# A four-block megakernel: first attention stage rebuilt and unrolled, GpSimd adds the rotary products, and work moved across three stage seams

### What is the reference?

```python
# block 0: causal attention, 32 query heads, 8 key/value heads of width 8, rotary embedding
out_r = x_r * cos - x_i * sin
out_i = x_r * sin + x_i * cos
...
# block 1: mixture of experts, 8 experts of width 640, top 2, plus two shared experts
# block 2: RWKV6 time mixing, 4 heads of width 64
# block 3: mixture of experts, 16 experts of width 176, top 2, plus a shared expert
def _layernorm(x, axis=-1, eps=1e-05):
    m = jnp.mean(x, axis=axis, keepdims=True)
    v = jnp.var(x, axis=axis, keepdims=True)
    return (x - m) / jnp.sqrt(v + eps)
```

### Which lines change?

Seven things change together.

1. The blocks of loads, masks and layer-norm statistics are gone. The first batch of x is loaded first, then the identity, the projection weights, the rotary tables and the rest of x, in the block of the projections; statistics are taken batch by batch between its tiles. A mask that nothing reads is dropped.
2. The loop of the projections is unrolled. GpSimd adds the cosine and sine products; ScalarE writes the first and second bf16 part, VectorE makes both remainders, the second straight into the third part. VectorE makes the first remainder of a pair one turn later and the third part two turns later.
3. TensorE turns pair U+1 and then projects pair U, in place of pair U+1.
4. In both shared-expert blocks the last batch is unrolled, and the row indices are made after its first chunk, ahead of its other chunks.
5. The first batch of the first layer's routed sums, with its statistics, is made at the end of the routed block and no longer in the RWKV block.
6. In the RWKV block the first two small weights are loaded first and waited for by themselves; the paired loads of batches 1 to 3 follow all small weights.
7. The square root for batches 1 to 3 comes later in ScalarE's order.

```diff
@@ -163,149 +163,214 @@
 def attention_projections(nc, X, W, consts, ln, heads, values):
...
         sb, ps, sem = shop.sb, shop.ps, shop.sem
+        stats = sb("stats", [P, TILES, 6])
+        veps = sb("veps", [P, TILES])
+        root = sb("root", [P, TILES])
+        mask32 = sb("mask32", [P, P])
         xn = sb("xn", [P, ST, D])
         xT = sb("xT", [P, ST, D])
-        rope_tmp = sb("rope_tmp", [P, ST, 2, NX])
+        turned = sb("turned", [P, ST, 2, NX])
         qk = sb("qk", [P, ST, NX])
...
         bank_p = [ps(f"bank_p{i}", [P, S]) for i in range(ST)]
-        names = ["xn_made", "xT_psum", "xT_made", "qkv_psum", "rope_made", "v_made", "split_made", "last_made"]
...
+        @block.sync
+        def _(sp):
+            sp.dma_start(X[:, 0:ST, :], W["x_view"][0]).then_inc(ln["loaded"][0], 16)
+            sp.dma_start(ident[:], W["c_ident"]).then_inc(s["ident_loaded"], 16)
+            sp.dma_start(W["wqkv"][:], W["wqkv_src"]).then_inc(W["attn_loaded"], 16)
+            sp.dma_start(cos[:], W["c_cos"]).then_inc(s["tables_loaded"], 16)
+            sp.dma_start(sin[:], W["c_sin"]).then_inc(s["tables_loaded"], 16)
+            for b in range(1, B):
+                sp.dma_start(X[:, ST * b:ST * (b + 1), :], W["x_view"][b]).then_inc(ln["loaded"][b], 16)
+            sp.dma_start(mask32[:], W["c_maskq"]).then_inc(s["mask_loaded"], 16)
+            sp.dma_start(W["wo"][:], W["wo_src"]).then_inc(s["wo_loaded"], 16)
+            sp.wait_ge(s["wo_loaded"], 16)
         @block.gpsimd
         def _(pool):
-            pool.memset(values[:], 0.0).then_inc(columns, 1)
-            pool.wait_ge(columns, 1)
-            pool.memset(values[:, :, :, HD:HD + 1], 1.0).then_inc(columns, 1)
-        ROPE, SPLIT = 4, 4
...
-            def normalise(b, half):
-                for t in (2 * half, 2 * half + 1):
-                    T = ST * b + t
-                    after(dve, s["xT_psum"], T - ST + 1)
-                    dve.tensor_scalar(xn[:, t, :], pick(X, T), mean_var[:, bass.ds(T, 1), 0],
-                                      rstd[:, bass.ds(T, 1)], ALU.subtract, ALU.mult).then_inc(s["xn_made"], 1)
...
-                        op.then_inc(s["rope_made"], 1)
-                for q, t in two:
-                    dve.wait_ge(s["rope_made"], UP + 2 * ROPE * U + 5 + q)
-                    dve.tensor_tensor(qk[:, t, :], rope_tmp[:, t, 0, :], rope_tmp[:, t, 1, :],
-                                      ALU.add).then_inc(s["rope_made"], 1)
-                for i in range(SPLIT):
-                    k = i // 2
-                    for q, t in two:
-                        if i == 0:
-                            dve.wait_ge(s["rope_made"], UP + 2 * ROPE * U + 7 + q)
-                        else:
-                            dve.wait_ge(s["split_made"], UP + 2 * SPLIT * U + 2 * i - 1 + q)
-                        x = by_head(qk[:, t, :] if k == 0 else rest[:, t, 0, :])
-                        if i % 2 == 0:
-                            dve.tensor_copy(part_of(b, t, k), x).then_inc(s["split_made"], 1)
-                        else:
...
-                                              ALU.subtract).then_inc(s["split_made"], 1)
-            pairs(dve, normalise, rotate_and_split)
+            def statistics(b):
+                mine = range(ST * b, ST * (b + 1))
+                dve.wait_ge(ln["loaded"][b], 16)
+                for T in mine:
+                    dve.bn_stats(stats[:, T, :], X[:, T, :]).then_inc(s["stats_made"], 1)
+                for T in mine:
+                    dve.wait_ge(s["stats_made"], T + 1)
+                    dve.bn_aggr(mean_var[:, T, :], stats[:, T, :]).then_inc(s["aggr_made"], 1)
+                dve.wait_ge(s["aggr_made"], ST * (b + 1))
+                dve.tensor_scalar(veps[:, ST * b:ST * (b + 1)], mean_var[:, ST * b:ST * (b + 1), 1], LN_EPS, None,
+                                  ALU.add).then_inc(s["veps_made"], 1)
+            def normalise(U):
+                b, half = divmod(U, 2)
+                if half == 0:
+                    dve.wait_ge(s["root_made"], b + 1)
+                    dve.reciprocal(rstd[:, ST * b:ST * (b + 1)], root[:, ST * b:ST * (b + 1)]).then_inc(s["rstd_made"], 1)
+                    dve.wait_ge(s["rstd_made"], b + 1)
+                for T, t in tiles(U):
+                    free(dve, s["xT_psum"], T - ST + 1)
+                    dve.tensor_scalar(xn[:, t, :], X[:, T, :], mean_var[:, T, 0:1], rstd[:, T:T + 1], ALU.subtract,
+                                      ALU.mult).then_inc(s["xn_made"], 1)
+            def rotate(U):
+                if U == 0:
+                    dve.wait_ge(s["tables_loaded"], 32)
+                for T, t in tiles(U):
+                    dve.wait_ge(s["qkv_psum"], T + 1)
+                    free(dve, s["qk_made"], T - ST + 1)
+                    x = bank_p[t][:, 0:NX]
+                    dve.tensor_tensor(turned[:, t, 0, :], x, cos[:, t, :], ALU.mult).then_inc(s["rot_made"], 1)
+                    for i in range(2):
+                        crossed, pair, sn = (a.rearrange("p (n two) -> p two n", two=2)
+                                             for a in (turned[:, t, 1, :], x, sin[:, t, :]))
+                        dve.tensor_tensor(crossed[:, i, :], pair[:, 1 - i, :], sn[:, i, :],
+                                          ALU.mult).then_inc(s["rot_made"], 1)
+            def first_rest(U):
+                for T, t in tiles(U):
+                    dve.wait_ge(s["p0_made"], T + 1)
+                    free(dve, s["p2_made"], T - ST + 1)
+                    dve.tensor_tensor(by_head(rest[:, t, :]), by_head(qk[:, t, :]), part_of(T, 0),
+                                      ALU.subtract).then_inc(s["rest_made"], 1)
+            def last_part(U):
+                for T, t in tiles(U):
+                    dve.wait_ge(s["p1_made"], T + 1)
+                    dve.tensor_tensor(part_of(T, 2), by_head(rest[:, t, :]), part_of(T, 1),
+                                      ALU.subtract).then_inc(s["p2_made"], 1)
+            statistics(0)
+            normalise(0)
+            for U in range(UNITS2 + 2):
+                if U + 1 < UNITS2:
+                    if (U + 1) % 2 == 0:
...
+                    if (U + 1) % 2 == 0:
+                        normalise(U + 1)
+                    else:
+                        normalise(U + 1)
+                        if U // 2 + 1 < B:
+                            statistics(U // 2 + 1)
+                if U < UNITS2:
+                    rotate(U)
+                if U == 1:
+                    dve.wait_ge(s["mask_loaded"], 16)
+                    dve.tensor_copy(consts["identb"][:], ident[:]).then_inc(s["masks_made"], 1)
+                    dve.tensor_copy(consts["maskq"][:], mask32[:]).then_inc(s["masks_made"], 1)
+                if 0 <= U - 1 < UNITS2:
+                    first_rest(U - 1)
+                if 0 <= U - 2 < UNITS2:
+                    last_part(U - 2)
+            dve.wait_ge(s["masks_made"], 2)
+            dve.wait_ge(s["p2_made"], TILES)
...
+            def xT_out(U):
+                for T, t in tiles(U):
+                    act.wait_ge(s["xT_psum"], T + 1)
+                    free(act, s["qkv_psum"], T - ST + 1)
                     act.activation(xT[:, t, :], bank_x[t][:, 0:D], ACT.Copy).then_inc(s["xT_made"], 1)
...
+            def values_out(U):
+                for T, t in tiles(U):
+                    act.wait_ge(s["rot_made"], 3 * (T + 1))
+                    act.activation(vals[:, T // ST, :, T % ST, :],
+                                   bank_p[t][:, NX:NX + NKV * HD].rearrange("p (h c) -> p h c", c=HD),
                                    ACT.Copy).then_inc(s["v_made"], 1)
+            def part_out(U, k):
+                for T, t in tiles(U):
+                    act.wait_ge(s[("qk_made", "rest_made")[k]], T + 1)
+                    act.activation(part_of(T, k), by_head((qk, rest)[k][:, t, :]),
+                                   ACT.Copy).then_inc(s[("p0_made", "p1_made")[k]], 1)
+            root_of(0)
+            act.wait_ge(s["columns"], 2)
+            xT_out(0)
+            for U in range(UNITS2 + 1):
+                if U + 1 < UNITS2:
+                    xT_out(U + 1)
+                    if (U + 1) % 2 == 1 and U // 2 + 1 < B:
+                        root_of(U // 2 + 1)
+                if U < UNITS2:
+                    part_out(U, 0)
+                    values_out(U)
+                if U:
+                    part_out(U - 1, 1)
         @block.tensor
         def _(pe):
-            pe.wait_ge(W["attn_loaded"], 16 * W["attn_loads"])
...
+            def turn_rows(U):
+                for T, t in tiles(U):
+                    pe.wait_ge(s["xn_made"], T + 1)
+                    free(pe, s["xT_made"], T - ST + 1)
                     for c in range(DC):
                         mm = pe.transpose(bank_x[t][:, c * P:(c + 1) * P], xn[:, t, c * P:(c + 1) * P], ident[:])
                     mm.then_inc(s["xT_psum"], 1)
```

(171 more changed lines are left out.)

120 lines of the change are left out of this document (22 added, 98 removed).

### What does the profiler show before the change?

One profiled execution on the slowest core, in us unless ns is written; L12 is line 12 of the kernel. 1 busy time (PEld: TensorE's weight loads), 2 busy tenths in 40 slices (PEclk: granted clock), 3 DMA queues, 4 the chain that ended last, 5 costly groups with the idle time before them and its releaser, 6 DMA issues. The chain is left out here.

```text
span 1617.8 us, 22496 instructions
## 1 busy us (share of the span) xinstructions
PE 1356.6 (84%) x6952; PEld 848.3 (52%) x6953; DVE 745.6 (46%) x1755; ACT 480.0 (30%) x1010; POOL 471.6 (29%) x619
## 2 busy tenths in 40 slices
PE   4499999998699999699999984888888766869992
PEld 2255555553446654466666651555555553436661
DVE  7667777773441111022222226476767665312224
ACT  2337677775211011012122111312131202013332
POOL 1013333332006000122222212233333311625773
PEclk9769999999999999899999996899999978989996
DMA  3122222210290000211111108000000004202235
GB/s 104 30 52 59 63 55 60 53 47 3 94 403 4 0 0 0 68 33 36 36 39 33 39 23 302 2 1 1 1 1 1 0 1 126 47 16 79 95 94 179
DMA packets 48267, 92.08 MB, mean 57 GB/s; under 512 B 12700, under 2 KB 25180, under 8 KB 46044
## 3 DMA queue, kind: packets, MB, share of 16 engines
q1 hardware_dynamic: 37884, 68.50, 13.4%
q0 software_dynamic: 10304, 22.59, 4.7%
HBM read 69.09 MB, written 21.97 MB: 56 GB/s over the span
## 5 line engine op out<-in xcount | busy, mean ns | idle before, releaser
L458 DVE TENSOR_REDUCE attn_neg<-attn_bank_s 128x1 f32<-128x384 f32 (+3 forms) x352 | 206.0, 636 | 89.5 <-PE attn_bank_s L531 82.4
L486 ACT ACTIVATE attn_PT<-attn_bank_e 128x512 f32<-128x512 f32 (+1 forms) x352 | 180.9, 564 | 93.6 <-PE attn_bank_e L545 80.9
L1224 PE MATMUL m0r_gu<-m0w_up,m0r_xgT 128*128 x468 | 175.7, 525 | 0.0
L529 PE MATMUL attn_bank_s<-attn_KT,attn_QT 72*128 72x384 bf16 (+3 forms) x512 | 144.2, 317 | 5.9 <-DMA attn_KT<-attn_q 5.9
L1010 PE MATMUL m0s_gu<-m0s_XT,m_w_shared_gu 128*128 (+1 forms) x320 | 140.5, 600 | 3.7 <-DMA m_w_shared_d<-m_shared_d 3.7
L687 POOL DMA_INDIRECT m_xg<-m_xn,m_token x86 | 82.8, 963 | 200.7 <-DVE m_token L942 164.0
L545 PE MATMUL attn_bank_e<-attn_QT,attn_KT 75*128 75x256 bf16 (+3 forms) x512 | 129.5, 307 | 1.7 <-DMA attn_QT<-attn_m 1.1
L1224 PEld LDWEIGHTS m0r_gu<-m0w_up,m0r_xgT 128*128 128x128 f32 x468 | 86.6, 192 | 77.7 <-issue 75.7
L426 POOL TENSOR_SCALAR_AFFINE_SELECT attn_PT<-attn_PT 128x512 f32<-128x512 f32 x128 | 81.4, 636 | 152.0 <-ACT attn_PT L486 152.0
L1184 DVE TENSOR_TENSOR m0r_h<-m0r_silu,m0r_gu 128x640 f32<-128x640 f32 x39 | 32.0, 821 | 186.7 <-ACT m0r_silu L1151 186.7
L531 PE MATMUL attn_bank_s<-maskq,identb 128*128 128x128 bf16 x512 | 104.3, 228 | 0.0
(11 more groups left out here) (308 smaller groups left out, 2327.0 us busy)
## 6 DMA issues: line engine op xcount, KB each, us to landing
m0w_up<-m_up SPq DMA_DIRECT2D x8, 1280.0 KB, 17.3
attn_QT<-attn_q SPq DMA_DIRECT2D x48, 192.0 KB
m1w_up<-m_up SPq DMA_DIRECT2D x4, 1408.0 KB, 15.0
m1r_pair<-m_y SPq DMA_DIRECT2D x16, 256.0 KB, 4.1
attn_q<-attn_SQ SPq DMA_DIRECT2D x16, 240.0 KB, 2.4
m_w_down_early<-m_down SPq DMA_DIRECT2D x4, 768.0 KB, 27.0
m_w_down_early<-m_down SPq DMA_DIRECT2D x4, 704.0 KB
m_w_shared_gu<-m_shared_gu SPq DMA_DIRECT2D x2, 1280.0 KB, 7.2
```

Source lines behind the costliest of these rows:

```text
L458: dve.tensor_reduce(neg[:, g % 2].rearrange("p (a i) -> p a i", i=ST)[:, a0:a1, i], by_head(bank_s[at % BANKS_S], a1 - a0, (i + 1) * P), A ...
L486: act.activation(PT[:, (ST * g + j) % PTS, a0 * width:a1 * width], bank_e[at % BANKS_E][:, 0:(a1 - a0) * width], ACT.Exp, scale=SCALE).the ...
L529: pe.matmul(bank[:, at0:at0 + width], QT[0:STACK, m % RING, a, half, i * P:(i + 1) * P], KT[0:STACK, m % RING, half, 0:width], start=True, ...
L1224: mm = pe.matmul(gu[:, i, 0:n], xgT[:, u % 2, c * P:(c + 1) * P], W["up"][:, bass.ds(e, 1), c, col:col + n].rearrange("p a n -> p (a n)"), ...
```

### How long did it take before?

| | us |
|---|---|
| median of 3 runs | 1620.63 (1619.4 to 1621.54) |
| the profiled execution | 1619.5, span 1617.8 |
| granted TensorE clock, mean | 0.924 of full speed |
| TensorE busy | 1356.6 (84%) |
| VectorE busy | 745.6 (46%) |
| first normalised tile of the projections starts | 14.67 |
| VectorE busy in the stretch 30 to 60 | 30.00 |
| VectorE idle, TensorE busy in the stretch 70 to 80 | 0.00 busy; 2.91 busy |
| last shared-expert matmul ends to first routed one, first layer | 664.5 to 675.9 |
| last routed matmul ends to first mixing matmul of RWKV | 964.2 to 995.0 |

### Faster or slower?

Change in run time: -0.59%.

The changed kernel takes 1609.84 us (median of 4 runs, 1607.33 to 1611.13) beside 1621.09 us for the kernel before; the ratio is 0.9941, 95% interval 0.9927 to 0.9956. The profiled execution took 1608.61 us, span 1606.9, mean granted TensorE clock 0.924 as before.

A forecast was written before the change was run, and what follows sets the result against it. The prediction took VectorE as the limit in the projections, with waits between it and TensorE in the new order. Its terms, 4 + 5.4 + 4.8 - 9, made 5.2 us gained: 1615.4 us, range 1605 to 1625.

The forecast's parts named there:

- 5.4 and 4.8 us at the seams: Shared-to-routed seams of both expert layers: gathers no longer follow the last sum, gaining 5.4 us and, in the second layer, 4.8.
- the projection stage gains 4 us: Projections at the kernel's start: rotation starts near 15 us, stage ends at 64.5; 4 us gained, range 8 gained to 3 lost.
- The 6.6: Projections: with VectorE waiting for TensorE in the new order, each pair of tiles takes 6.6 us or more, as before.
- the 5.2 us of a pair at VectorE's own pace: Projections: 0.44 and 0.55 us per tile off VectorE leave about 5.2 us per pair; not expected, would give 1605 us.
- its way to a bad end: Projections: TensorE's idle gaps cost its clock; pairs take 8 us, stage ends 8 late, 1627 us; over 0.2% slower: chance 0.16.
- 9 us lost at the RWKV seam: Routed-to-RWKV seam: GpSimd's 7.1 us of memsets exposed, second loads queue; first mixing matmul from 995.0 to about 1004, 9 lost.

### Why was the prediction right in its range, and where its steps missed?

**The main cause of the measured 0.6% is the two shared-to-routed seams,** the stretches from the last sum of the shared experts to TensorE's first instruction in the routed ones. The change makes the row indices of the routed experts behind the first chunk of the last batch, so the four GpSimd gathers, and GpSimd's wait behind them, no longer stand between the last sum and the end of the block. With this part alone the kernel took 1602.3 us, ratio 0.990; with this part alone undone the changed kernel took 1623.4 us in place of 1609.8. The traces give 8.3 and 8.4 us. By these two comparisons the rest of the change together costs 4 to 6.5 us.

**The step "5.4 and 4.8 us at the seams" was mis-sized: 10.2 foreseen, 16.7 measured.** It counted only how long the gathers ran behind the last sum (5.4 us in the second layer too, so its 4.8 was misread) and held the end of the block itself to cost the same either way. It doesn't. Where four indirect DMAs had just been issued, the next block's first matmul came 5.4 to 5.5 us behind the end of the last issue in the first layer and 4.4 us in the second; where GpSimd had been idle, it came 2.5 and 1.4 us behind the last sum. With the gathers moved across the end of the block, so that the last was issued 1.1 us behind the last sum, the first seam was 6.5 us long, where a fixed price of the block's end would have made 3.6. The difference is the DRAIN with which GpSimd ends its part of a block: in all eight traces it ended 3.2 to 3.4 us behind the end of the last gather's issue in both layers, and in the seams where the gathers came late, the engines met only then. It isn't only a wait for the gathered rows, whose last packet was through 1.8 us before the DRAIN ended; what fills those 1.8 us stays open.

**The step "the projection stage gains 4 us" was wrong in sign: it lost 5.5.** The reason for not crediting VectorE's saved work was right: TensorE now turns pair U+1, which VectorE has only just normalised, before it projects pair U, which VectorE needs next, so the two engines take turns. But a pair was put at 6.6 us, "as before", and five of the seven steps from one pair's rotation to the next took 7.6 to 9.6 us (the first 5.6, the last 4.4). The 6.6 was no gain to begin with: before the change such a step took 5.7 us in five of seven cases, not the 6.7 that come of dividing the stage from its first normalised tile by eight.

```profile
34.99 0.88 DVE L226 TENSOR_TENSOR proj_rope_tmp<-proj_bank_p,cos 128x320 f32<-128x320 f32 x2
...
40.76 0.89 DVE L226 TENSOR_TENSOR proj_rope_tmp<-proj_bank_p,cos 128x320 f32<-128x320 f32 x2
...
46.49 0.88 DVE L226 TENSOR_TENSOR proj_rope_tmp<-proj_bank_p,cos 128x320 f32<-128x320 f32 x2
```

So the foreseen gain came only from rotation that starts earlier (at 13.7 us in place of 22.6), and the longer pairs used it up. Nor do its terms give the 5.2 us of a pair at VectorE's own pace: 6.7 less two tiles of 0.44 and 0.55 is 4.7.

Two things had no price in the 6.6 us. One is TensorE's clock: it now idled 3.1 to 3.9 us ahead of the turns of most pairs, and its granted clock was 0.76 to 0.84 of full speed in each 10 us between 20 and 70, where before the change it had been 0.83 to 1.00; the eight projection matmuls of a pair took 3.5 to 4.4 us in all pairs but the last, where with TensorE's old order they took 2.85 in six of eight. The other is that GpSimd's sum slows VectorE: the first remainders took 775 ns in the mean in place of 480 (1.14 to 1.15 us in the seven that ran beside most of a sum), and 485 with the sum moved back. The prediction named this as its way to a bad end, with pairs of 8 us and a stage that ends 8 us late, but gave it as a rival and not as the centre. With only TensorE's old order put back into the changed kernel, VectorE's wait for the projection fell from 18.7 to 0.0 us and the kernel took 1586.2 us, ratio 0.979: the order alone is worth 23.6 us, more than all the change brought.

The Trainium skill says, in "GPSIMD Engine Reference", section 8 (Key points), that GpSimd shares its SBUF interfaces with VectorE and contends with VectorE instructions "in a 2-port perf mode or with two SBUF inputs". The trace agrees: the first remainder, with two SBUF inputs, took 775 ns in the mean; the cosine product, which reads one input from PSUM, took 490 ns against 481. The same section says that VectorE is about twice as fast for elementwise work: here the sum took 930 ns on GpSimd and 483 ns on VectorE.

**The step "9 us lost at the RWKV seam" had the right sign and cause and was too large: 5.4.** Here the first batch's loads and sums had moved ahead of the end of the routed block, to shorten the way into RWKV. The memsets on GpSimd did come into the open (VectorE waited 8.9 us from its last instruction of the block before to the end of them), and the second batch's loads did queue (4.2 us more). But the block began at 978.3 and not at 984.3. Before the change the loads stood behind the end of the block, 7.6 us behind the end of the last scatter's issue, of which GpSimd's DRAIN took 6.1. Now they began 1.6 us behind it and the DRAIN ran beside them, so the block's end came 1.8 us behind VectorE's last instruction. It is the same mis-sized end of a block as at the other seams.

**A term was missing: RWKV itself became 4.7 us shorter.** ScalarE's square root for the later batches had made the decay wait for VectorE's sums; TensorE idled 3.3 us, and the eight key matmuls behind it ran at half clock for the most part, 6.4 us in place of 3.7. With the root put back early this wait came back (3.3 us of TensorE idle, 6.2 us for the matmuls), but the kernel's time rose only from 1609.8 to 1610.7 us. The shortening itself holds in the other traces: RWKV took 353.4 to 356.1 us in the five with all the RWKV changes and 358.1 and 361.3 us in the two without any; with the early root it took 356.6. So what the root is worth by itself isn't settled.

**The total was right by luck, because misses of both signs cancelled.** The steps were put at +4, +5.4, +4.8 and -9 us, 5.2 us gained; the traces show -5.5, +8.3, +8.4 and -5.4, then +4.7 in RWKV and +0.3 elsewhere, 10.9 us gained. The time of 1609.8 us lies in the range of 1605 to 1625, not at its centre of 1615.4.

### What carries over to other kernels?

- When two engines feed each other in a software pipeline, write down for each turn which instruction of the other engine its first instruction needs, and whether that was made in this turn or the one before. A saving on the busiest engine was lost here because TensorE's two steps for different pairs had been put in the wrong order.
- Issue indirect DMAs well ahead of the end of a block. Behind them, the end of a block took some 3 us more here than behind an idle GpSimd, on top of the issue itself, and some 6 us more behind a scatter. Look in the trace for the DRAIN of GpSimd.
- Work that moves ahead of a barrier to shorten a chain pulls out of overlap whatever ran beside it. Look for what the other engines did in that time; here it was 7 us of memsets.

### What did the runs show that was not expected?

The attention stage begins at half clock (1.2 GHz) in every trace and stays there for 36 to 42 us after its first matmul, though TensorE is busy nearly all the time from some 13 us on. The length isn't fixed. Two kernels with the same code up to this point, the one with the early square root and the one with the row indices behind the last sums, differ in it. Their rows by stretch (window: busy us of PE, PEld, DVE, ACT and POOL with counts, then granted clock, DMA share, GB/s), the early root first:

```profile
110.00:112.00 2.00, 2.00 (x13) 0.64 (x6) 0.36 (x1) 0.00 (x0) 0.32 (x1) 0.55 0.30 58
112.00:114.00 2.00, 2.00 (x21) 0.93 (x20) 1.58 (x3) 1.14 (x3) 0.64 (x1) 1.00 0.00 0
```

```profile
114.00:116.00 2.00, 2.00 (x13) 1.08 (x10) 0.38 (x1) 0.60 (x1) 0.00 (x0) 0.50 0.02 4
116.00:118.00 2.00, 2.00 (x23) 1.63 (x21) 1.17 (x3) 1.74 (x4) 1.39 (x5) 0.85 0.00 0
```

TensorE is busy for the whole of all four windows, but full speed comes back near 112 us in one and near 116.5 us in the other. The stage, from its first matmul to the next layer's first tile, took 361.6 us in the first and 363.5 in the second. So single traces differ by 2 us in a stretch whose code is the same, and the 0.8 us between the kernel with the early root and the changed kernel can't be read further. Why the length differs stays open.
